# First batch rotated by VectorE, the small set-up one step later, x turned ahead of V's products, and four PSUM banks for the last down products

## The diff under test

- q and k of entry 0 are rotated by VectorE in step -3 (new `rotate_first`, with its own semaphore between its parts), and their low parts are made by VectorE in step -2 (`split_first`). GpSimd does entries 1 and on as before.
- The small set-up of TensorE, ScalarE and VectorE moves from the end of step -3 to the end of step -2. SP loads what it needs in step -3 as before.
- In the first stage `turn_x(t + 3)` comes before `weigh_v(t - 1, 2)` and `project_v(t + 1)` in TensorE's order, and `logits(t - 4)` before `bias_qk(t + 3)` in VectorE's.
- In the units GpSimd's `split_weights` (the routing weights of a new group, seven times) moves from s = 1 to s = 5, and VectorE's `add_att(t - 2)` to the head of s = 3.
- The four down products of the last unit go to four PSUM banks, not to one.

```diff
+        def y_bank(u, t):
+            return (Y_ps, G_ps, V_ps, X_ps)[t] if u == UNITS - 1 else Y_ps
...
             def rotate_cos(n):
-                if has(n):
+                if has(n) and n:
...
             def rotate_sin(n):
-                if has(n):
+                if has(n) and n:
...
             def qk_low(n):
-                if has(n):
+                if has(n) and n:
...
                     if s == 1:
-                        g, k = routed(t - 2)
-                        if k == 0:
-                            split_weights(g)
                         a_high(t - 4)
                         a_low(t - 4)
...
-                    if s == 5 and not by_dma(t - 1):
-                        att_low(t - 1)
+                    if s == 5:
+                        if not by_dma(t - 1):
+                            att_low(t - 1)
+                        g, k = routed(t - 2)
+                        if k == 0:
+                            split_weights(g)
...
-                need(pe, s_y_sb, 4 * u + t)
+                need(pe, s_y_sb, 4 * u + (t if u < UNITS - 1 else 0))
...
-                    mm = three_pass(pe, Y_ps[:, 0:D], lambda a, k: U[:, u % 2, a, k, t * P:(t + 1) * P],
+                    mm = three_pass(pe, y_bank(u, t)[:, 0:D], lambda a, k: U[:, u % 2, a, k, t * P:(t + 1) * P],
...
                 scores(t, 1)
+                turn_x(t + 3)
                 weigh_v(t - 1, 2)
                 project_v(t + 1)
-                turn_x(t + 3)
...
-                if t == FIRST + 2:
+                if t == FIRST + 3:
                     pe.wait_ge(s_small_in, SMALL_IN)
...
-                if t == FIRST + 2:
+                if t == FIRST + 3:
                     act.wait_ge(s_small_in, SMALL_IN)
...
+            def rotate_first():
+                dve.wait_ge(s_rope_in, ROPE_IN)
+                dve.wait_ge(s_qk_sb, 1)
+                dve.tensor_tensor(by_head(rot_a[:, :]), by_head(qk[:, :]),
+                                  rope[:, 0, :, :].unsqueeze(2).broadcast_to([P, 2, HEADS, HD]),
+                                  ALU.mult).then_inc(s_rot_cos, 1)
+                for half in range(2):
+                    a = dve.tensor_tensor(
+                        halves(rot_b[:, :])[:, :, :, half, :], halves(qk[:, :])[:, :, :, 1 - half, :],
+                        rope[:, 1, :, half * 8:half * 8 + 8].unsqueeze(2).broadcast_to([P, 2, HEADS, 8]),
+                        ALU.mult)
+                a.then_inc(s_rot_sin, 1)
+                dve.wait_ge(s_rot_cos, 1)
+                dve.wait_ge(s_rot_sin, 1)
+                dve.tensor_tensor(rot_a[:, :], rot_a[:, :], rot_b[:, :], ALU.add).then_inc(s_rot, 1)
+
+            def split_first():
+                dve.wait_ge(s_qk_hi, 1)
+                dve.wait_ge(s_rot, 1)
+                dve.tensor_tensor(QS[:, :, 2, :], rot_a[:, 0:D].rearrange("p (h d) -> p h d", d=HD),
+                                  QS[:, :, 0, :], ALU.subtract)
+                dve.tensor_tensor(K_own[:, :, :, 1, :],
+                                  rot_a[:, D:2 * D].rearrange("p (a e d) -> p e a d", e=2, d=HD),
+                                  K_own[:, :, :, 0, :], ALU.subtract).then_inc(s_qk_lo, 1)
...
                 h_stats(t - 2)
+                if t == FIRST + 3:
+                    split_first()
 
                 p_low(t, 1)
+                logits(t - 4)
                 bias_qk(t + 3)
+                if t == FIRST + 2:
+                    rotate_first()
                 h_moments(t - 2)
-                logits(t - 4)
...
-                if t == FIRST + 2:
+                if t == FIRST + 3:
                     dve.wait_ge(s_rw_hi, 2)
...
+                    if s == 3:
+                        add_att(t - 2)
                     if s == 4:
                         bias_qk(t + 3)
...
-                    if s == 3:
-                        add_att(t - 2)
```

More of the change, by code:

```diff
@@ L262, in flamingo_kernel @@
         s_v_lo = sem("v_lo")
+        s_rot_cos = sem("rot_cos")
         s_rot_sin = sem("rot_sin")
@@ L382, in split_ready, with by_head, halves @@
                 eng.wait_ge(w_again[m][u % 2], 16 * (u // 2 + 1 - E // 2))
+        def y_bank(u, t):
+            return (Y_ps, G_ps, V_ps, X_ps)[t] if u == UNITS - 1 else Y_ps
+        def by_head(a):
+            return a.rearrange("p (c h j) -> p c h j", c=2, j=HD)
+        def halves(a):
+            return a.rearrange("p (c h t j) -> p c h t j", c=2, t=2, j=HD // 2)
         block = ctx.enter_context(nc.Block())
@@ L603, in split_h @@
                                        ALU.subtract).then_inc(s_h_lo, 1)
[L605 to L609, removed]
             def rotate_cos(n):
-                if has(n):
+                if has(n) and n:
                     pool.wait_ge(s_qk_sb, n + 1)
-                    if n == 0:
+                    if n == 1:
                         pool.wait_ge(s_rope_in, ROPE_IN)
@@ L1552, in weighted @@
                 need(dve, s_added[t], 16 * u)
-                dve.tensor_scalar(Y[:, t, :], Y_ps[:, 0:D], slots[:, u % 2, t, 0:1], None,
+                dve.tensor_scalar(Y[:, t, :], y_bank(u, t)[:, 0:D], slots[:, u % 2, t, 0:1], None,
                                   ALU.mult).then_inc(s_y_sb, 1)
```

## The program it belongs to

```python
# x, ctx: (64, 128, 256) fp32; 16 heads of 16; 16 experts, DFF 512, capacity 64
h0 = layernorm(x)
q = rope(h0 @ Wq.T + bq); k = rope(ctx @ Wk.T + bk); v = ctx @ Wv.T + bv
x1 = x + tanh(g_xattn) * (softmax(q k.T / 4) v @ Wo.T + bo)
h = layernorm(x1)
logits = silu(h @ rw1) @ rw2                      # (64, 128, 16)
probs = softmax(logits over the 128 tokens)       # each expert picks tokens
wgt, idx = top_k(probs, 64); wgt /= wgt.sum(-1) + 1e-9
y = (silu(h[idx] @ w1) * (h[idx] @ w2)) @ w3 * wgt
out = x1 + tanh(g_ffn) * scatter_add(idx, y)
```

## The kernel as it stood

| what | before |
|---|---|
| median of 3 runs | 2668.23 us (2666.47 to 2668.77) |
| the profiled execution, its span | 2667.05 us, 2665.2 us |
| busy share of the span: PE, DVE, ACT, POOL | 97%, 72%, 59%, 78% |
| 45 to 110 us (65.00): PE, DVE, ACT busy, granted clock | 53.43, 50.72, 53.60, 0.84 |
| 110 to 170 us (60.00): PE, DVE, ACT busy, granted clock | 47.70, 50.67, 52.62, 0.95 |
| 235 to 2646 us (2411.00): PE, DVE, ACT busy, granted clock | 2389.24, 1748.47, 1392.50, 1.00 |
| 2646 to 2656 us (10.00): PE, DVE, POOL busy | 5.92, 2.10, 7.32 |

### Its profile

One profiled execution on the slowest core, in us unless ns is written; L12 is line 12 of the kernel. 1 busy time (PEld: TensorE's weight loads), 2 busy tenths in 40 slices (PEclk: granted clock), 3 DMA queues, 4 the chain that ended last, 5 costly groups with the idle time before them and its releaser, 6 DMA issues. The chain is left out here.

```text
span 2665.2 us, 61102 instructions
## 1 busy us (share of the span) xinstructions
PE 2572.2 (97%) x20640; PEld 1708.7 (64%) x20640; DVE 1925.6 (72%) x3665; ACT 1569.2 (59%) x3646; POOL 2081.5 (78%) x1994
## 2 busy tenths in 40 slices
PE   6888999999999999999999999999999999999997
PEld 4775666666666666666666666666666666666664
DVE  5887889777886877777787787878777655555543
ACT  5887676665665666566656656656665544444442
POOL 5776887878888888888888888888878776666666
PEclk8999999999999999999999999999999999999999
DMA  5876888879989989988987998899898755555554
GB/s 138 164 151 162 207 223 201 210 155 182 194 169 185 183 175 196 174 185 181 197 178 165 200 180 183 181 180 193 171 194 168 166 133 127 126 128 127 127 129 89
DMA packets 665651, 451.63 MB, mean 169 GB/s; under 512 B 499456, under 2 KB 608000, under 8 KB 665344
## 3 DMA queue, kind: packets, MB, share of 16 engines
q1 hardware_dynamic: 591616, 380.59, 56.8%
q0 software_dynamic: 73728, 67.14, 21.9%
HBM read 228.43 MB, written 100.66 MB: 123 GB/s over the span
## 5 line engine op out<-in xcount | busy, mean ns | idle before, releaser
L45 PE MATMUL bank<-X,W 128*128 128x512 f16 x6144 | 1458.4, 380 | 2.0 <-ACT X L1122 1.5
L699 POOL DMA_INDIRECT out_dram<-Y,slot_row x512 | 820.9, 1603 | 199.9 <-DVE Y L1553 115.9
L45 PEld LDWEIGHTS bank<-X,W 128*128 128x128 f16 x6144 | 582.8, 98 | 545.4 <-issue 2.2
L688 POOL TENSOR_TENSOR U<-sg,U 128x512 f16<-128x512 f32 x512 | 654.5, 1278 | 292.0 <-ACT U L1122 291.1
L45 PE MATMUL bank<-W,U 128*128 128x256 f16 x6144 | 757.5, 273 | 2.4 <-DVE Y L1553 1.7
L45 PEld LDWEIGHTS bank<-W,U 128*128 128x128 f16 x6144 | 590.4, 98 | 106.1 <-DVE Y L1553 2.6
L1122 ACT ACTIVATE U<-sg 128x512 f16<-128x512 f32 x512 | 323.9, 633 | 532.1 <-DVE sg L1575 529.2
L1568 DVE SCALAR_TENSOR_TENSOR sg<-sg,bank 128x512 f32<-128x512 f32 x512 | 350.9, 685 | 367.4 <-ACT sg L1256 364.2
L1256 ACT ACTIVATE sg<-bank 128x512 f32<-128x512 f32 x512 | 305.5, 597 | 296.7 <-PE bank L45 278.6
L1122 ACT ACTIVATE X<-bank 128x512 f16<-128x512 f32 (+1 forms) x513 | 302.0, 594 | 173.4 <-PE bank L952 161.8
L1575 DVE SCALAR_TENSOR_TENSOR sg<-bank,sg 128x512 f32<-128x512 f32 x512 | 349.9, 683 | 19.7 <-DVE sg L1568 0.9
(11 more groups left out here) (129 smaller groups left out, 2634.5 us busy)
## 6 DMA issues: line engine op xcount, KB each, us to landing
W<-w_split SPq DMA_DIRECT2D x336, 512.0 KB, 6.1
w_raw<-in_w_dram SPq DMA_DIRECT2D x48, 512.0 KB, 5.0
w_split<-W SPq DMA_DIRECT2D x48, 512.0 KB, 3.5
x_in<-in_x_dram SPq DMA_DIRECT2D x64, 128.0 KB, 4.0
c_in<-in_ctx_dram SPq DMA_DIRECT2D x64, 128.0 KB
x_res<-in_x_dram SPq DMA_DIRECT2D x64, 128.0 KB
out_dram<-x SPq DMA_DIRECT2D x64, 128.0 KB
out_dram<-Y,slot_row POOLq DMA_INDIRECT x512
```

Of the source, the lines that this page charges most:

```text
L45: mm = eng.matmul(out, stationary(a, k), moving(b, k), start=(first and n == 0), stop=(last and n == len(todo) - 1), skip_group_check=True)
L688: pool.tensor_tensor(U[:, u % 2, LO, f, :], sg[:, f % 2, :], U[:, u % 2, HI, f, :], ALU.subtract).then_inc(s_u_lo, 1)
L699: pool.indirect_dma_start(out=out_rows, out_offset=bass.IndirectOffsetOnAxis(ap=slot_row[:, u % 2, t:t + 1], axis=0), in_=Y[:, t, :], in_o ...
```

## Forecast, written ahead of the run

TensorE, busy 2389.24 of 2411 us in the units, was taken as the bound, so changes before them move the end one for one; 2 - 5.5 - 1.5 - 1 = -6 us gave 2662.2 us, range 2655.5 to 2667.5.

## On the chip

Run time stayed within half a per cent, up by 0.22%.

The changed kernel takes 2675.01 us (median of 12 runs, 2671.92 to 2678.06) against 2669.18 us (2665.77 to 2671.78, 12 runs) before: ratio 1.0022, 95% interval 1.0013 to 1.0030. It is slower by 5.8 us where I forecast 6 us faster; the time lies above the range.

A forecast was written before the change was run, and what follows sets the result against it.

The forecast's parts named there:

- Earlier `add_att` and the moved split can recover little of the 21.8 us that TensorE is idle: 1.5 us gained.: In the units: earlier residual sum and later split of routing weights recover little of TensorE's 21.8 us idle, 1.5 us gained.
- I put the start at 2 us lost.: Start: later set-up stands TensorE about 4.5 us and weight splits hold entry 2; earlier rotation gives some back; 2 us lost.
- Most of the 7.3 us counts: 5.5 us gained: First stage: turning x early removes most of VectorE's 7.3 us wait for ScalarE's part of x, 5.5 us gained.
- nearly gapless: First stage, the other steps: VectorE has almost no idle time, so an earlier x only makes room elsewhere; ScalarE's 19.6 us do not count.
- Three gaps shorter by a third of a us, 1 us gained: End: with four banks GpSimd's issue, 1.55 us and a short gap, replaces 2.06 us per product; 1 us gained.
- The way to a slower time that I named: Start and first stage: set-up's 4.5 us and 4 us of splits hold entry 2, early x brings nothing: 2674 us; slower 0.08.

## Afterwards

### Why the prediction was wrong

**The main cause.** The kernel got slower because, in the stage of the units, VectorE makes the residual sum before it weighs the down product (at s = 3), and no longer after it. With these two operations put back in their old order and all the rest of the change kept, the kernel took 2659.55 us, 0.9970 of the kernel before (0.9958 to 0.9982), against 1.0022 for the whole change. With that exchange alone made in the kernel before, it took 1.0038 (1.0024 to 1.0051). All the rest together is a gain of 8 us; the exchange costs 14 us on top of it. That gain is not where I looked for it: in the traces 7.5 us of it lie in the units, where GpSimd splits the routing weights later, 1.0 us at the end, and next to nothing in the first stage.

**The mechanism.** The selection is the group of four small matmuls that TensorE makes once per unit. The weighed product starts a chain that nothing in it can shorten: GpSimd's addition of rows waits for it, the rotation by sine stands behind the addition in GpSimd's order, VectorE's bias of q and k waits for the rotation, the next weighing stands behind the bias, and TensorE's selection waits for that. It measured 5.54 us before and 5.55 us after. The exchange put the residual sum, 0.39 us, ahead of it, and TensorE lost 0.16 to 0.46 us in each of 38 units, 11.9 of the 12.5 us between the traces with and without the exchange. The wait that showed this was in the trace of before, and the forecast did not follow it. The rows of before and after, from 235 to 2640 us, total us, times, longest:

```profile
DVE qk L1468 <- POOL rot_b L626: 78.1, 43, 4.4
```
```profile
DVE qk L1473 <- POOL rot_b L630: 85.0, 44, 2.9
```

Before, VectorE stood idle for GpSimd in 43 places, with further work of its own behind the wait that TensorE needed. The exchange lengthens this wait at either place of the split: from 78.1 to 94.5 us when made alone in the kernel before, and from 67.8 to 85.0 us beside the rest of the change. When the rotation was set ahead of the addition of rows on GpSimd, TensorE's waits at the selection fell from 17.7 us to 0.9 us, which shows the link. That kernel still took 1.0010 of the time of before, since the rotation then ran beside VectorE's picks (3.36 us became 4.71 us for one) and TensorE waited 17.9 us for the residual sum.

**The step that failed: "Earlier `add_att` and the moved split can recover little of the 21.8 us that TensorE is idle: 1.5 us gained."** I took TensorE's idle time as a bound on what the units could change. It bounds a gain, not a loss, and even the gain was read too small: measured from the first to the last selection of the units, the trace of before has 2401.2 us, the one with the moved split and no exchange 2393.7 us (-7.5), two with the exchange and no moved split 2410.2 and 2407.5 us (+9.0 and +6.3), and the one with both 2406.2 us (+5.0). The clock is part of these numbers. Behind waits of TensorE of 1.87 us and more at the changes of group (where a new group of 8 entries begins and GpSimd splits its routing weights), the trace of before has three short stretches at half clock (granted clock 0.51, 0.52 and 0.51), which cost 4.8 us; the 2410.2 us hold two, 3.0 us; the others hold none. So the moved split saves 2.7 us of waits and the 4.8 us of half clock behind them, and the exchange costs 11 to 12.5 us at full clock. TensorE's busy time hid what the half clock cost, and the bound of 21.8 us left it out. I gave a number of 1.5 us to two moves without following either to the wait that ends last.

**"I put the start at 2 us lost."** The mechanism is there, the size at the end open. The bias of q and k of entry 3 came 2.9 us later, and the splits of weights held entry 2 as forecast. With the set-up alone put back, the first selection of the units came 1.9 us earlier (243.3 against 245.2 us), but the time was 1.0022 of before, as for the whole change. What of the 2 us reaches the end is below what these runs resolve.

**"Most of the 7.3 us counts: 5.5 us gained", by turning x early.** The direction fits, the size may be a little high, and neither is clear of noise: with x turned late again the kernel took 1.0039 of before in place of 1.0022, 4.5 us, with intervals that overlap, and the first selection came 3.7 us later than the mean of four kernels that turn it early. ScalarE's wait for x fell from 19.6 us to 12.9 us and VectorE's behind it from 7.3 us to 2.6 us, 4.7 us of it. VectorE was called nearly gapless in the other steps, but the page of before has it busy 50.72 of 65 us from 45 to 110 us. Start and first stage together were forecast at -3.5 us, and the two runs just named would make it -2 us; no gain is to be seen. The first stage of before ended at 244.4 and 246.0 us in two traces, the changed one at 245.2, 244.1, 247.9 and 244.7 us in four, so the means differ by 0.3 us the other way. This is the second part of the miss, about 4 us. Its cause stays open: no run takes back VectorE's rotation of entry 0 or the earlier place of the logits alone, and the spread of 3.8 us hides what they do.

**"Three gaps shorter by a third of a us, 1 us gained" at the end.** The sum was right by chance: the gaps shrank by 0.2 us, not a third, so 0.6 us (2.06 to 1.86 us from one addition to the next), and 0.4 us more came from the last addition to the end of the span (9.9 to 9.5 us). No run has the four banks alone.

**The way to a slower time that I named**, set-up and splits of weights kept on the path of entry 2 and nothing won by x, gave 2674 us, close to what was measured, by a path that the runs refute: with the set-up back the ratio stays at 1.0022.

### What to carry to other kernels

Where several engines run a fixed order of work, an exchange of two short operations moves everything that waits, through any number of engines, for the one that now comes second. Before exchanging, list who waits for each of the two and follow the one whose waiters come back to the busiest engine soonest: here the weighed product had a chain of 5.5 us behind it that ended at TensorE, and the residual sum only a wait of 0.35 us. Ask for the waits of the engines that are not the bottleneck as well; an idle VectorE in front of work that TensorE needs is on the path. And before two traces are compared stage by stage, compare their granted clock in short stretches: here a mean of 1.00 over 2411 us hid 4.8 us in one of them.

### What the runs showed of the hardware

- VectorE's pick (a comparison of two tensors in SBUF, 128x512 fp16) took 0.68 us where no GpSimd operation was under way, 3.36 us beside two of GpSimd's tensor operations (kernel before), and 4.71 us beside four (the kernel with the rotation ahead of the addition); in both of these cases it ended 0.56 to 0.57 us after the last of them. It was held until GpSimd was through rather than slowed in proportion. This agrees with the Trainium skill, "SBUF — State Buffer", section "Who interferes with whom", which has a VectorE instruction with two SBUF inputs contend with GpSimd's reads and calls the contention an exclusive lock.
- In the units TensorE's granted clock fell to half (0.50 to 0.52) six times in the eight traces, each time at or right behind the end of a wait of TensorE of 1.87 to 2.43 us. Eleven other waits of 1.88 to 2.74 us were followed by full clock, so such a wait allowed the fall and did not force it. The four traces whose waits there stayed under 1.2 us show none. Five of the stretches can be priced against a trace at full clock: 1.3 to 1.65 us each. The three in the kernel before cost 4.8 us, behind waits of 2.43, 1.89 and 1.87 us. Removing a wait of 2 us can so win more than the wait.
- At full clock the stage of the units repeats very closely between executions: 2406.2, 2406.2 and 2406.3 us in three kernels with the same units. Two others that share theirs took 2410.2 and 2407.5 us, and the two stretches at half clock in the first account for 3.0 us by the selections around them. The first stage of one and the same program ended anywhere between 244.1 and 247.9 us. A gain of 2 us there does not show in one trace.
